# Head sums of a five-token attention: VectorE reductions exchanged for TensorE products with a 0/1 matrix

## The edit

The product of a token with the query and key weights is made with the roles of weight and activation exchanged, so that its result has 128 features on the partitions and 128 images along the free axis, in four pieces of 128 columns. Values are made as before. VectorE makes all products of pairs of tokens (feature on partition). For each of the 25 pairs TensorE then multiplies the two halves of the product, as the stationary operand, with a 128 x 8 matrix of zeros and ones; this sums over the 16 features of each head and brings the images back to the partitions, in one bank of PSUM. These products stand at three places of TensorE's program (SUM_AT). The scores are scaled and biased by one VectorE operation that reads PSUM, where five read SBUF; GpSimd lays out the bias ahead of time. The class token's value product moves behind its query and key product and the head sums, and one of the five output sums begins later.

```diff
@@ -76,7 +76,8 @@
-        WARM_BANK = 2
+        WARM_BANK = 0
+        SCORE_BANK = 2
@@ -131,10 +132,10 @@
-        aq = sb("aq", [P, T, C])
-        akv = sb("akv", [P, T, 2 * C])
-
-        att_raw = sb("att_raw", [P, T, H16, T])
+        aqk = sb("aqk", [P, T, 2 * C])
+        av = sb("av", [P, T, C])
+        head_of = sb("head_of", [P, H8])
+        rel_wide = sb("rel_wide", [P, T, H16, T])
...
@@ -380,6 +383,7 @@
+        SUM_AT = {48: ((0, 0), (1, 0), (1, 1)), 53: ((2, 0), (2, 1)), 56: ((3, 0), (3, 1), (4, 0), (4, 1))}
...
@@ -413,12 +417,11 @@
 
             found = []
             for kind, w in extras(s - 1):
-                if (kind, w) == ("qkv", NW - 1):
-                    found.append((kind, w, 1))
-                else:
-                    found += [(kind, w, part) for part in range(2 if kind == "qkv" else 1)]
+                found += [(kind, w, part) for part in range(2 if kind == "qkv" and w < NW - 1 else 1)]
             if s == QKV_STEP[NW - 1] + 2:
-                found.insert(0, ("qkv", NW - 1, 0))
+                found.insert(0, ("qkv", NW - 1, 1))
+            if s == CLASSO + 5:
+                found.append(("qkv", NW, 1))
             if s == BIAS_STEP:
                 found.append(("kv_bias", 0, 0))
             if s == KEY_STEP:
...
@@ -485,21 +488,22 @@
         COUNT = MAX_BLOCKS
         x_rows = nc.dram_tensor("x_rows", [SPARE + TOK, C + TAGS], F32, kind="Internal").ap()
         y_rows = nc.dram_tensor("y_rows", [SPARE, C], F32, kind="Internal").ap()
-        POOL_PAIRS = 3
         DVE_TILES = 2
         ACT_TILES = 3
 
-        def pairs_step(w):
-            return PAIR_STEP[w] if w < NW else CLASSO + 5
-
-        def pair_products(eng, w, own, a, b):
-
-
-            if own:
-                return eng.tensor_tensor(prod[:, 0:w + 1, :], akv[:, T - 1 - w:T, 0:C],
-                                         aq[:, w, :].unsqueeze(1).broadcast_to([P, w + 1, C]), ALU.mult)
-            return eng.tensor_tensor(prod[:, w + 1 + a:w + 1 + b, :], aq[:, a:b, :],
-                                     akv[:, T - 1 - w, 0:C].unsqueeze(1).broadcast_to([P, b - a, C]), ALU.mult)
+        def own_pairs(w):
+
+            return [(w, v) for v in range(w, -1, -1)]
+
+        def other_pairs(w):
+
+            return [(v, w) for v in range(w)]
+
+        def pairs_at(w, part):
+
+            return max(1, 2 * w) if part == 0 else 2 * w + 1
+
+        raw_scores = psum[:, SCORE_BANK, 0:T * H16 * T].rearrange("p (i h j) -> p i h j", i=T, h=H16)
 
         def chunk(h, j):
 
...
@@ -729,7 +733,7 @@
                 elif kind == "gkv":
                     nc.scalar.activation(gkv_sb[:, w, :], src[:, 0:H8 + C], ACT.Copy).then_inc(result_copied, 1)
                 elif kind == "qkv":
-                    dst = aq[:, w, :] if part == 0 else akv[:, T - 1 - w, :]
+                    dst = (aqk, av)[part][:, T - 1 - w, :]
                     nc.scalar.activation(dst, src[:, 0:dst.shape[1]], ACT.Copy).then_inc(result_copied, 1)
                 else:
                     nc.scalar.activation(res[:, ("proj", "mod", "gproj").index(kind), :], src[:, 0:C],
...
@@ -947,8 +951,12 @@
                 if w == 0:
                     pe.wait_ge(qkv_loaded, 16 * 6)
                 wait_bank(pe, i)
-                a, b = (0, C) if part == 0 else (C, 3 * C)
-                nc.tensor.matmul(psum[:, result_bank(i), 0:b - a], ident[:], row["qkv_b"][:, a:b], start=True, stop=False)
+                if part == 1:
+                    nc.tensor.matmul(psum[:, result_bank(i), 0:C], ident[:], row["qkv_b"][:, 2 * C:], start=True, stop=False)
+                    return
+                for m in range(2 * KC):
+                    nc.tensor.matmul(psum[:, result_bank(i), m * P:(m + 1) * P], row["qkv_b"][0:1, m * P:(m + 1) * P],
+                                     all_ones[0:1, :], start=(m == 0), stop=False, skip_group_check=True)
 
             def turn_patches(t):
                 pe.wait_ge(patches_gathered, t + 1)
...
@@ -1026,7 +1034,7 @@
                 elif part == 0 and w < NW - 1:
                     qkv_bias(w, 0)
                     qkv_bias(w, 1)
-                elif part == 0 and w == NW:
+                elif part == 1 and w == NW:
                     qkv_bias(w, 1)
                 pe.wait_ge(turn_copied, ti + 1)
                 if kind == "kv":
...
@@ -1043,8 +1051,7 @@
                     b = plain_turns[ti] % 3
                     wt, width = {"query": (wq_sb[:], C), "proj": (proj_sb[:], C), "mod": (mod_sb[:], C),
                                  "gkv": (gwv_c[:], H8 + C), "gquery": (gwq_sb[:], C), "gproj": (gproj_sb[:], C),
-                                 "qkv": (qkv_w[:, :, 0:C] if part == 0 else qkv_w[:, :, C:3 * C],
-                                         C if part == 0 else 2 * C)}[kind]
+                                 "qkv": (qkv_w[:, :, 2 * C:], C)}[kind]
                     passes = [(turn_f[:, b, k * P:(k + 1) * P], wt[:, k, :]) for k in range(KC)]
                 if kind == "gkv" and w == 0:
                     pe.wait_ge(gwv_centred, 1)
...
@@ -1053,6 +1060,14 @@
                                  "gproj": (gproj_loaded, 2)}.get(kind, (wkv_loaded, 1))
                 if w in (0, NW):
                     pe.wait_ge(loaded, 16 * count)
+                if kind == "qkv" and part == 0:
+                    for m in range(2 * KC):
+                        for c in range(KC):
+                            last = nc.tensor.matmul(psum[:, bank, m * P:(m + 1) * P], qkv_w[:, c, m * P:(m + 1) * P],
+                                                    turn_f[:, b, c * P:(c + 1) * P], start=False, stop=(c == KC - 1),
+                                                    skip_group_check=True)
+                    last.then_inc(projected, 1)
+                    return
                 for m, (p, m_w) in enumerate(passes):
                     last = nc.tensor.matmul(psum[:, bank, 0:width], p, m_w, start=(m == 0 and kind != "qkv"),
                                             stop=(m == len(passes) - 1))
...
+
+            def sum_heads(w, part):
+
+                pe.wait_ge(pairs_made, pairs_at(w, part))
+                if w == 0:
+                    pe.wait_ge(heads_made, 1)
+                    pe.wait_ge(patch_lo_done, 2 * NT)
+                for i, v in (own_pairs, other_pairs)[part](w):
+                    a, b = T - 1 - i, T - 1 - v
+                    for c in range(KC):
+                        last = nc.tensor.matmul(raw_scores[:, i, c * H8:(c + 1) * H8, b], att_prod[:, a, b, c * P:(c + 1) * P],
+                                                head_of[:], start=(w == 0 and c == 0), stop=True, skip_group_check=True)
+                last.then_inc(pairs_scored, 1)
 
             for s in range(STEPS):
                 if s < NT:
...
@@ -1088,8 +1116,8 @@
                     else:
                         project(kind, w, part)
                 if s == QKV_STEP[NW - 1] - 1:
+                    qkv_bias(NW - 1, 0)
                     qkv_bias(NW - 1, 1)
-                    qkv_bias(NW - 1, 0)
                 if s == CLASSO + 1:
                     qkv_bias(NW, 0)
                 for item in turns(s):
@@ -1097,14 +1125,18 @@
                 if s in LOW_STEP:
                     weight_low(LOW_STEP.index(s))
                 keep_warm(WARM.get(s, 0))
-
-
-            def begin_sums():
+                for w, part in SUM_AT.get(s, ()):
+                    sum_heads(w, part)
+
+
+            def begin_sums(first, end):
 
                 pe.wait_ge(token_done, NW)
                 pe.wait_ge(last_token_done, 1)
                 pe.wait_ge(result_copied, len(result_order) - len(DVE_RESULTS))
-                for n, i in enumerate(ATT_ORDER):
+                if end == T:
+                    pe.wait_ge(shifted, NW + 2)
+                for n, i in list(enumerate(ATT_ORDER))[first:end]:
                     nc.tensor.matmul(psum[:, SUM_BANK[n], 0:C], ident[:], hs[:, i, :], start=True, stop=False)
 
             def sum_tokens(n):
...
@@ -1143,11 +1175,12 @@
                                             start=(n == 0 and k == 0), stop=(k == KC - 1), skip_group_check=True)
                 last.then_inc(gate_scored, 1)
 
-            begin_sums()
+            begin_sums(0, T - 1)
             for j in range(len(LOW_STEP), J):
                 weight_low(j)
             keep_warm(WARM_ATTEND, TURN_BANK)
             sum_tokens(0)
+            begin_sums(T - 1, T)
             sum_tokens(1)
             sum_tokens(2)
             turn_attended(0)
...
@@ -1387,6 +1420,11 @@
+            link(nc.gpsimd.memset(head_of[:], 1.0))
+            link(nc.gpsimd.affine_select(out=head_of[:], in_=head_of[:], compare_op=ALU.is_gt, fill=0.0, base=1,
+                                         pattern=[[-DK, H8]], channel_multiplier=1))
+            nc.gpsimd.affine_select(out=head_of[:], in_=head_of[:], compare_op=ALU.is_gt, fill=0.0, base=DK,
```

(83 more changed lines are left out.)

## The computation

```python
q = heads(x @ Wq + bq)                      # x: (128, 5, 256), 16 heads of 16
k = heads(x @ Wk + bk)
v = heads(x @ Wv + bv)
scores = jnp.einsum('bhid,bhjd->bhij', q, k) / jnp.sqrt(jnp.float32(dk))
bias = rel_emb[:, rel_idx]                  # by head and i - j + (L - 1)
attn = jax.nn.softmax(scores + bias[None], axis=-1)
out = jnp.einsum('bhij,bhjd->bhid', attn, v)
h = _layernorm(h + out)
```

## Baseline

| | before |
|---|---|
| median of 3 runs | 373.19 us |
| profiled execution, its own time | 372.31 us |
| its span | 370.4 us |
| PE (TensorE matmul) busy | 347.6 us, 94% |
| DVE (VectorE) busy | 268.2 us, 72% |
| ACT (ScalarE) busy | 183.3 us, 49% |
| POOL (GpSimd) busy | 164.8 us, 45% |
| chain that ended last | PE 64%, DVE 23%, ACT 5%, issue 5%, POOL 3% |

### Its profile

The page is one execution under the profiler, slowest core; times in us unless marked ns, Lnnn a source line. Parts: engine busy times, 40 slices in busy tenths (PEclk is TensorE's granted clock), DMA queues, the critical chain, the costliest instruction groups (busy, mean ns, idle before and its releaser), DMA issues.

```text
span 370.4 us, 6923 instructions
## 1 busy us (share of the span) xinstructions
PE 347.6 (94%) x2284; PEld 305.9 (83%) x2284; DVE 268.2 (72%) x597; ACT 183.3 (49%) x468; POOL 164.8 (45%) x199
## 2 busy tenths in 40 slices
PE   8899999999999999998998996989999999999895
PEld 8798998989898988986555555888998999999784
DVE  1832343987758674866778898778678999997976
ACT  1555655555556555554463221133344777776531
POOL 4442236653654546736111400444652344446843
PEclk9999999999999999999999998989999999999999
DMA  7990051478992000060003003000246376574222
GB/s 280 421 232 9 1 190 35 169 223 202 315 365 73 3 0 3 0 228 0 2 0 114 1 1 115 0 6 26 77 123 234 114 237 200 159 258 143 66 77 71
DMA packets 30335, 44.21 MB, mean 119 GB/s; under 512 B 3825, under 2 KB 25057, under 8 KB 30305
## 3 DMA queue, kind: packets, MB, share of 16 engines
q1 hardware_dynamic: 29344, 41.18, 34.3%
q0 software_dynamic: 960, 2.64, 2.4%
HBM read 33.78 MB, written 10.04 MB: 118 GB/s over the span
## 4 chain that ended last, share of the span: by engine, by line
PE 64%; DVE 23%; ACT 5%; issue 5%; POOL 3%; DVEq 0%; ACTq 0%; POOLq 0%
PE psum L1057 18%; PE psum L978 16%; PE psum L1232 4%; PE psum L962 4%; PE psum L1217 4%; PE psum L1192 4%; PE psum L1014 3%; DVE h_hi L2123 3%; DVE h_lo L2125 3%; PE psum L1178 2%; PE psum L908 2%; POOL rs L1395 1%; DVE w_lo L2108 1%; PE psum L951 1%; PE psum L1115 1%
## 5 line engine op out<-in xcount | busy, mean ns | idle before, releaser
L1606 DVE TENSOR_TENSOR patch_lo<-psum,patch_hi 126x384 fp32r<-126x384 f32 x72 | 31.9, 484 | 55.1 <-ACT patch_hi L679 55.1
L978 PE MATMUL psum<-conv_hi,patch_hi 126*128 126x258 f32 x180 | 53.9, 300 | 0.0
L1405 POOL TENSOR_TENSOR redsum<-redsum,cen 128x258 f32<-128x258 f32 x32 | 25.9, 808 | 60.5 <-ACT cen L689 60.5
L1509 POOL TENSOR_TENSOR w_lo<-w_raw,w_hi 128x512 fp32r<-128x512 f32 x23 | 33.1, 1439 | 43.0 <-ACT w_hi L813 43.0
L978 PE MATMUL psum<-conv_hi,patch_lo 126*128 126x258 f32 x180 | 51.0, 284 | 0.0
L978 PE MATMUL psum<-conv_lo,patch_hi 126*128 126x258 f32 x180 | 50.9, 283 | 0.0
L978 PEld LDWEIGHTS psum<-conv_lo,patch_hi 126*128 126x128 f32 x180 | 34.2, 190 | 0.0
L978 PEld LDWEIGHTS psum<-conv_hi,patch_hi 126*128 126x128 f32 x180 | 34.1, 189 | 0.0
L978 PEld LDWEIGHTS psum<-conv_hi,patch_lo 126*128 126x128 f32 x180 | 34.0, 189 | 0.0
L718 ACT ACTIVATE kv<-psum 128x512 f32<-128x512 f32 x36 | 21.6, 599 | 23.9 <-PE psum L1057 23.9
L689 ACT ACTIVATE cen<-psum 128x258 f32<-128x258 f32 x36 | 14.0, 388 | 39.2 <-PE psum L978 39.2
(11 more groups left out here) (334 smaller groups left out, 1018.3 us busy)
## 6 DMA issues: line engine op xcount, KB each, us to landing
w_raw<-in_L_ffn_W_dram SPq DMA_DIRECT2D x14, 1024.0 KB, 5.4
lines<-in_x_dram SPq DMA_DIRECT2D x6, 1764.0 KB, 8.4
x_rows<-zeros SPq DMA_DIRECT2D x1, 3770.0 KB, 21.9
y_rows<-zeros SPq DMA_DIRECT2D x1, 3072.0 KB, 23.7
x_block<-x_rows SPq DMA_DIRECT2D x6, 260.0 KB, 4.3
y_rows<-y_block SPq DMA_DIRECT2D x4, 256.0 KB, 5.9
out_dram<-h SPq DMA_DIRECT2D x5, 128.0 KB, 1.7
conv_raw<-in_L_tok_conv_w_dram SPq DMA_DIRECT2D x1, 588.0 KB, 3.9
```

The lines of the kernel that those rows point to most:

```text
L978: last = nc.tensor.matmul(dst, p, w, start=(m == 0), stop=(m == len(passes) - 1))
L1405: nc.gpsimd.tensor_tensor(redsum[:, w % 2, :], redsum[:, w % 2, :], cen[:, t % CEN_RING, :], ALU.add).then_inc(red_summed, 1)
L1509: nc.gpsimd.tensor_tensor(lo(u), raw, hi(u).bitcast(F32), ALU.subtract).then_inc(pool_lo_done, 1)
L1606: V.tensor_tensor(patch_lo[0:K, t % 2, a:b, :], psum[0:K, PATCH_BANK[(2 * t + g) % 3], 0:(b - a) * P].rearrange("p (k t) -> p k t", t=P), ...
```

## A guess before measuring

The prediction took one serial chain through TensorE, ScalarE and VectorE, between local attention and experts, as the bound. Scores about 3 us late, plus 4.5 at the exponential, less 1 to 1.5, gave about +6: 379 us, range 374.5 to 382.5.

## Measured

Change in run time: +4.8%.

The changed kernel takes 391.5 us (median of four runs, 387.59 to 393.13) against 373.27 us (372.33 to 373.83) for the one before: ratio 1.0482, 95% interval 1.0439 to 1.0525. It is slower by 18 us, three times the forecast of 6 and outside its range.

A forecast was written before the change was run, and what follows sets the result against it.

The forecast's parts named there:

- the class token's 16 pairs of head sums at 5.8 us: TensorE after the class turn: 16 pairs of head sums at 0.36 us each, 5.8 us, within 9.0 instead of 10.15.
- The query and key products of the class token: TensorE after the class turn: 2.1 us for queries and keys, estimated as three quarters of 2.74 for all three.
- the scores 3 us late: End of the score stretch: after all terms up to the scaling, the shifted scores come about 3 us late.
- 1 to 1.5 comes back as TensorE stays busy: Behind the scores: of the exponential's +4.5 us, 1 to 1.5 us is regained because TensorE stays busy.
- 0.36 us for a pair: Price of each head-sum pair on TensorE, two 8-column products, taken from the gate's products of that shape.
- Two groups of head sums in front of TensorE's transposes of the local result and of the class state: TensorE's order: four pairs before the local turn, about +1.5 us; bias and five pairs before the class turn, about +2.3.
- The exponential behind ScalarE's weight copies: ScalarE's order: the exponential waits behind a weight copy and starts nearly 7 us after the scores instead of 2.2: +4.5.

The follow-up runs named there:

- the last kernel: Changed kernel with 128-column head sums, the exponential ahead of weight copies 4 and 5, and no warm products before the first token sum (10 before): 377.59 us, ratio 1.0141.

## Looking back

### Why the prediction was wrong

**What happened.** The prediction was 379 us, 6 us slower; the change costs 18.2 us (391.5 us). The main cause of the slowdown is TensorE's clock. The head sums are products with a 128 x 128 stationary operand and only 8 moving columns. Behind them the granted clock fell to half, and from 226 to 242 us it was 0.50 throughout, while TensorE was busy for 15.44 of the 16 us. With the same products, in the same number and order, made 128 columns wide, the clock stayed at 1.00 there and the kernel took 381.09 us. So the loss against the kernel before falls from 18.2 to 8.5 us: some 10 us, more than half, are the clock's. Fifty such products put into the kernel before, with nothing else of the change, cost 9.4 us, and 4.7 us when they had 128 columns. The Trainium skill ("TensorE: Matmul & The Clock Gate", Part 1, the clock gate) says that the granted clock has the two levels 1.2 and 2.4 GHz and follows how busy TensorE has been lately. The two levels are what the trace shows. The busy time of a profile doesn't tell which one is granted: TensorE and its loads were busy for 6.00 of 6.00 us at 0.50 with the 8-column sums (226 to 232 us) and for 6.00 of 6.00 us at 1.00 with the 128-column sums (220 to 226 us).

**Direction: right.** The prediction argued that the sums leave VectorE only to stand in TensorE's serial order, and that VectorE's saving isn't worth that. At full clock (the 128-column sums) the scores are ready at 227.08 us against 222.10, and the kernel is 8.5 us slower.

**The step that failed: the class token's 16 pairs of head sums at 5.8 us ("16 pairs at 0.36"), and with them every other TensorE term, were priced at full clock.** In the change those 16 pairs took 10.94 us. The query and key products of the class token took 3.36 us (forecast 2.1, at full clock 2.05), and its value product, four sums begun and the first of four weight parts, all behind the head sums, ran at half clock too. The forecast had the scores 3 us late; they were 11.8 us late. No term stood for the clock, except in the wrong direction: "1 to 1.5 comes back as TensorE stays busy".

**A term mis-sized: 0.36 us for a pair.** It was read in the kernel before from the start of the gate's two 8-column products to the start of the transposes behind them. Two narrow products with another kind behind them do take 0.36 (216.54 to 216.90 us where a 128-column product followed each pair), but part of the loading then falls into the product behind: both together, six pieces, took 0.67 or 0.11 a piece. At full clock the 16 pairs take 7.31 us, 0.46 each, when they are of 128 columns, and the first four pairs of the change, of 8 columns, take 1.85 us, 0.46 each as well. Over 25 pairs that is 2.5 us more than forecast. That 6 and 2.5 add up to the 8.5 us lost at full clock is in part luck, as the first token sum was 9.3 us late there (237.50 us for 228.21). For the narrow products it is the price of loading the stationary operand, since the loads are busy throughout and the columns make hardly any difference: 0.114 us for each of 64 pieces. The Trainium skill (the same page, "LDWEIGHTS (loading the stationary operand)") has the columns of the stationary operand over 1.2 as nanoseconds, an estimate of 107 ns for 128 columns; the trace agrees within 8 ns.

**Two groups of head sums in front of TensorE's transposes of the local result and of the class state: right in kind.** The forecast had 1.5 us at the local result; at full clock its turn was 2.3 us late, of which 1.8 us are the four pairs (202.25 to 204.04). The class turn was 5.1 us late, forecast 4.5.

**The exponential behind ScalarE's weight copies: right in size at full clock, but not the only path.** "Nearly 7 us after the scores" measured 6.4 us with the 128-column sums (227.08 to 233.48). But moving it ahead of the copies let it start 7.7 us earlier in the changed kernel and the first token sum only 0.3 us. TensorE's own order came to that sum at the same time: the class value, the sums begun, four weight parts and ten warm products stand ahead of it. In the kernel before, the sums begun, the weight parts and the warm products ran from 216.44 us on, under VectorE's last reductions and the softmax, and TensorE then waited 2.79 us for VectorE. The forecast had no term for this second path. With 128-column sums, dropping the ten warm products and moving the exponential together gave 3.5 us (377.59 us).

**What stays open.** In the changed kernel itself, moving the exponential lowered the median by 3.5 us while the profiled end didn't move; the single times overlap and go with the clock that each execution got. That the head sums stand ahead of the turns wasn't undone by itself, nor was the turned query and key product, so the 5.0 us that the last kernel still loses aren't divided among them.

### What to carry to other kernels

Before moving reductions to TensorE, count moving columns beside products: with a few columns each, the product costs what its stationary operand costs to load (0.46 us for two fp32 products here), and a run of them can take everything behind it to half clock (here 0.50 from 226 to 242 us). Widening them with zeros cost next to no time and kept the clock. And when an engine on the critical path takes over another's work, list what stood in its program behind that place: it had been hidden under the work that is now gone.

### What the runs showed of the hardware that was not expected

- From 226 to 232 us of the changed kernel TensorE was busy for 6.00 of 6.00 us, with loads of stationary operands for 6.00 of 6.00 us, and its granted clock was 0.50.
- Products of 8 and of 128 columns with a fresh fp32 stationary operand take nearly the same time at full clock (1.85 us against 1.95 us for 16 pieces), so the extra columns are nearly free. A run of 64 pieces of 8 columns took 10.94 us, its first part at full clock and the rest at half; of 128 columns, at full clock, it took 7.31 us.
- The loads slow with the clock as well: the six pieces of a pair and its added product took 0.67 us at clock 1.00 and 1.28 us at 0.50.
- One product of 128 columns behind every two of 8 held the clock at 1.00 from 204 to 208 us but left it at 0.50 from 220 to 250 us; with all head sums 128 columns wide it was 1.00 from 200 to 250 us.
